# Weighing the values on two column tiles of 64 queries instead of four of 32

## The chip, the cores and the metric

The kernel runs on all 8 cores of one Trainium2 chip, two dies of four cores. Every core executes the same program on its own data, and there is no communication between them. The metric is the time on the device, in microseconds, of the slowest core. Before the change the median of three runs is 44.8 us (44.62 to 45.09).

## The reference

The input x is 4 batches of 1024 positions of 128 features. Three layers follow each other, each with a residual:

```
x = x + 0.5 * ffn(layernorm(x))       # fft along the features, a complex 128x128 matrix, inverse fft, real part, bias
x = x + attn(layernorm(x))            # retention, below
x = x + 0.5 * ffn(layernorm(x))
```

The middle layer is retention with 8 heads, keys of 16 and values of 32:

```
q, k, v, g = x@wq, (x@wk)*16**-0.5, x@wv, x@wg          # per head: q, k 16 wide, v 32 wide
qr, kr = rotary(q), rotary(k)
qk = einsum('bhik,bhjk->bhij', qr, kr) * mask           # mask: 0 above the diagonal, a decay per head below it
qk = qk / clip(abs(qk.sum(-1)), 1)
out = einsum('bhij,bhjd->bihd', qk, vr)                 # the values, weighed
out = out * rsqrt(mean(out*out, -1) + 1e-5)             # per head
return (silu(g) * out) @ wo
```

## The kernel before

**Tiling.** Each core has one half of one batch: 512 positions of its own (OWN = 4 chunks of CHUNK = 128), and, for the second half, the 512 positions before them (PRE = 4 chunks), of which it needs only one sum. All data are fp32. Decays are folded into scales of the values and into per-row floors, so inside a chunk the mask is only causal.

**Retention in chunks.** For a chunk t the output is the sum of two parts, both in one bank of PSUM, `ps_o[t]`, as 128 queries by 8 heads of 33 columns (VA = 33: 32 values and a column of ones, which gives the denominator):

- inside the chunk: `scores` (L835, its matmuls at L850) puts keys times queries into PSUM for two heads and two chunks at a time, on four row tiles of 32; VectorE applies the causal mask in `masked` (L557, the operation at L561) and writes `probs`, laid out with the keys on the partitions; `weigh(t)` (L855, matmuls at L865) multiplies them with the scaled values `v_aug`.
- from everything before the chunk: `across(t)` (L868, L871), one whole-array matmul of the queries `q_t[t]` with `state[t]`, 264 columns wide. The state lies in one PSUM bank: `state_before` (L820, matmuls at L824 and L825) starts it from the positions before, `state_on(t)` (L874, L881) adds a chunk on four column tiles of 32, and VectorE's `masked_state(t)` (L552, L555) copies it out.

**weigh.** `probs[:, t, h, i:i+32]` is the stationary operand, 128 keys by 32 queries; `v_aug[:, t, h, :]` is the moving one, 128 keys by 33 columns. The output goes to partitions i to i+32 of the bank, and those partitions are the column tile of the array. Four i make a head, 8 heads a chunk. The first head has `start=True`, which clears the flags of its partitions; the later heads write to other columns.

**What follows.** When `across(t)` is done, ScalarE squares the output (`squares`, L394, L396), VectorE sums the squares and builds the root's argument (`head_sums` L579, `denominators` L575, `head_weights` L585), ScalarE takes the root (`head_root`, L405), VectorE the inverse (`head_inverse`, L589), GpSimd scales the gates (`gates_scaled`, L263), and VectorE writes y (`heads_scaled`, L594). TensorE then transposes y (`y_transposed`, L893), adds the residual (L900), projects (L906), transposes again (L913) and applies the third layer's matrix (L917); VectorE finishes and SyncE's queue stores each chunk. A matmul or transpose from a helper stands in the profile with the line of the call.

**Order.** Everything is ordered by hand. Each engine has its list of calls, in which instructions run in order, and waits on semaphores. On TensorE the part around the change is (L953 to L970): scores(1), products_transposed (L817, L818), weigh(0), state_before, weigh(1), state_on(0), across(0), state_on(1), across(1), weigh(2), state_on(2), across(2), weigh(3), across(3), y_transposed(0), residual_added(0), y_transposed(1), residual_added(1), out_projection(0). `state_before` waits for ScalarE's copies L377 and L378 of what products_transposed wrote; `state_on(t)` and `across(t)` wait for `masked_state(t)`; weigh(2) and weigh(3) wait for the masked scores of the second pair. On VectorE the order is masked(1,1), masked_state(0), masked(1,2), masked_state(1), masked(1,3), then the sums. On ScalarE it is squares(0), squares(1), head_root(0), head_root(1), squares(2), head_root(2), squares(3), then the copies of the transposed y (L414) and x2 (L418). All loads from HBM have landed before this part.

Of the kernel before, what the change touches and what calls it, by code (L numbers as in the profile page):

```python
# [13 lines left out]
CHUNK = 128  # L14
# [5 lines left out]
VA = VAL + 1  # L20
# [28 lines left out]
def macaron_kernel(nc, w_ffn, fourier, x_first, x_second, x_third, x_before, bias_rows, w_qk, w_vg, w_out, table,  # L49
# [7 lines left out]
    with ctx:  # L57
        def sb(name, shape, dtype=fp32):
            return ctx.enter_context(nc.sbuf_tensor(name, shape, dtype))
# [47 lines left out]
        probs = sb("probs", [128, OWN, HEADS, CHUNK])  # L107
# [18 lines left out]
        ps_o, ps_yt, ps_x2t = [b4, b5, b6, b3], [b7, b0, b4, b5], [b7, b0, b4, b5]  # L126
# [583 lines left out]
        def _(pe):  # L710
            mm, transpose = nc.tensor.matmul, nc.tensor.transpose
# [143 lines left out]
            def weigh(t):  # L855

                pe.wait_ge(s_v, t + 1)
                if t == 0:
                    pe.wait_ge(s_sg, OWN)
                    pe.wait_ge(s_v_in, OWN)  # L860
                for h in range(HEADS):
                    if h % 2 == 0:
                        pe.wait_ge(s_p, HEAD_PAIRS * (t // 2) + h // 2 + 1)
                    for i in range(0, CHUNK, 32):
                        mm(ps_o[t][i:i + 32, h * VA:(h + 1) * VA], probs[:, t, h, i:i + 32],  # L865
                           v_aug[:, t, h, :], start=(h == 0), stop=True, skip_group_check=True)

            def across(t):  # L868
# [84 lines left out]
            scores(1)  # L953
            products_transposed()
            weigh(0)
            state_before()
            weigh(1)
            state_on(0)
            across(0)
            state_on(1)  # L960
            across(1)
            weigh(2)
            state_on(2)
            across(2)
# [87 lines left out]
```

## Time and profile before

| | us |
|---|---|
| median of 3 runs | 44.8 (44.62 to 45.09) |
| profiled execution, its own time | 44.46 |
| its span on the slowest core (core 5) | 42.7 |
| spans of the other cores | 41.0 to 42.1 |
| PE busy, PEld busy | 37.0 (87%), 25.2 (59%) |
| DVE, ACT, POOL busy | 27.4 (64%), 18.7 (44%), 20.8 (49%) |
| the chain that ended last, share on PE | 67% |

The span runs from the first to the last instruction of a core; what the profiled execution's own time has beyond it lies around the program. PE is TensorE's matmuls, PEld its weight loads, DVE VectorE, ACT ScalarE and POOL GpSimd. An fp32 matmul stands in the trace as two passes, each with a weight load and a matmul record; a transpose is one pass. The duration of a matmul record is longer than the time until the next one can start, since matmuls are pipelined, so the pace is read from the starts of neighbours, or from how long n of them last together less the duration of one.

### The profile page before, as it was taken

To read this page: it belongs to the slowest core of one execution; us is meant where nothing else is said; L and a number is where in the kernel's file an instruction comes from. 1 tells how busy PE (TensorE), PEld (TensorE's weight loads), DVE (VectorE), ACT (ScalarE), POOL (GpSimd) and SP (SyncE) were. 2 spreads that over 40 slices of the span, in tenths; PEclk is the share of its full clock that TensorE was granted. 3 is DMA by queue.
4 is the path that set the end of the run, shared out by engine and by line. 5 is a ranking of instruction groups with operands and counts; after the bars stand their busy time and mean duration, and the time that the engine had idled before them with its cause. 6 is when DMAs were issued, how large, how long until landed. Compare 5 with 4: busy or idle time off the path is not lost.

```text
span 42.7 us, 1266 instructions; the slowest of 8 cores (41.0 to 42.7 us)
## 1 busy us (share of the span) xinstructions
PE 37.0 (87%) x463; PEld 25.2 (59%) x463; DVE 27.4 (64%) x83; ACT 18.7 (44%) x53; POOL 20.8 (49%) x46
## 2 busy tenths in 40 slices
PE   2999995609999999999999799999999999999500
PEld 1333953208368765988464485866496789996300
DVE  0002018249640999979999981939999999857900
ACT  0058420051250037723874981790355286697200
POOL 4820007609924279999998998000008354525000
PEclk9999999999555999999999999999999999999999
DMA  0089388999994000000000000000000000002041
GB/s 0 2 282 235 120 114 302 285 332 288 335 336 155 9 0 0 0 0 0 0 0 15 8 0 8 0 15 0 0 0 15 0 0 8 0 0 61 2 137 45
DMA packets 2742, 3.32 MB, mean 78 GB/s; under 512 B 432, under 2 KB 1840, under 8 KB 2736
## 3 DMA queue, kind: packets, MB, share of 16 engines
q1 hardware_dynamic: 1728, 2.16, 17.1%
q10 hardware_dynamic: 1008, 1.09, 8.3%
q8 instruction: 3, 0.05, 0.5%
q14 instruction: 3, 0.02, 0.1%
HBM read 2.99 MB, written 0.26 MB: 76 GB/s over the span
## 4 chain that ended last, share of the span: by engine, by line
PE 67%; DMA 17%; SPq 3%; issue 2%; DVE 2%; DVEq 1%; ACT 1%
DMA x_own<-x_third 17%; PE bank L796 9%; PE bank L865 7%; PE bank L770 6%; PE bank L871 6%; PE bank L850 5%; PE bank L906 5%; PE bank L779 4%; PE bank L749 4%; PE bank L739 4%; PE bank L813 3%; PE bank L893 3%; PE bank L802 2%; PE bank L900 2%; PE bank L824 1%
## 5 line engine op out<-in xcount | busy, mean ns | idle before, releaser
L561 DVE TENSOR_TENSOR probs<-bank,cst 128x512 f32<-128x512 f32 x8 | 5.1, 679 | 1.1 <-PE bank L850 1.1
L263 POOL TENSOR_TENSOR og<-sg,rstd 128x256 f32<-128x256 f32 x3 | 1.9, 625 | 6.7 <-DVE rstd L589 6.5
L718 PE MATMUL bank<-const-bfloat16-1.0 128*128 128x512 bf16 x10 | 4.1, 544 | 0.8 <-PEq L1045 0.8
L796 PE MATMUL bank<-w_c,x1t_o 128*128 128x512 f32 x8 | 4.2, 606 | 0.0
L240 POOL TENSOR_TENSOR xb_o<-x_own,half_bias 128x256 f32<-128x256 f32 x2 | 1.4, 724 | 5.6 <-DVE half_bias L498 4.2
L362 ACT ACTIVATE v_aug<-bank,rs_2o 128x256 f32<-128x256 f32 x4 | 1.9, 473 | 3.0 <-PE bank L796 3.0
L865 PEld LDWEIGHTS bank<-v_aug,probs 128*32 128x32 f32 x256 | 2.6, 109 | 0.9 <-issue 0.7
L269 POOL TENSOR_TENSOR xb<-x,half_bias 128x128 f32<-128x128 f32 x4 | 2.0, 494 | 2.3 <-ACT x L418 2.3
L749 PE MATMUL bank<-wts,cst 128*128 128x256 f32 (+1 forms) x4 | 2.4, 694 | 0.8 <-DMA wts<-w_qk 0.8
L865 PE MATMUL bank<-v_aug,probs 128*32 128x33 f32 x256 | 3.1, 198 | 0.0
L770 PE MATMUL bank<-x1t_o,w_c 128*128 128x256 f32 x8 | 2.9, 505 | 0.0
L871 PE MATMUL bank<-state,qk_t 128*128 128x264 f32 x8 | 2.9, 438 | 0.0
L770 PEld LDWEIGHTS bank<-x1t_o,w_c 128*128 128x128 f32 x8 | 2.0, 262 | 1.3 <-issue 0.5
L535 DVE TENSOR_TENSOR term<-bank,turn 128x512 f32<-128x512 f32 x2 | 1.4, 692 | 1.9 <-PE bank L770 1.9
L494 DVE TENSOR_SCALAR neg_im<-front 128x128 f32<-128x128 f32 x1 | 0.2, 227 | 3.7 <-DMA front<-w_ffn 3.7
L718 PEld LDWEIGHTS bank<-const-bfloat16-1.0 128*128 128x128 bf16 x10 | 1.2, 124 | 2.2 <-issue 2.2
L343 ACT COPY w_c<-bank 128x256 f32<-128x256 f32 (+1 forms) x2 | 1.0, 479 | 3.5 <-PE bank L749 3.5
L330 ACT ACT_TABLE_LOAD x1 | 1.3, 1283 | 2.7 <-issue 2.7
L906 PE MATMUL bank<-wts,y_t 128*128 128x128 f32 x16 | 2.4, 284 | 0.0
L739 PE MATMUL bank<-m_c,x_own 128*128 128x128 f32 x8 | 1.4, 297 | 1.2 <-DMA x_own<-x_third 1.2
L385 ACT ACTIVATE q_eo<-qk_t,tab 128x256 f32<-128x256 f32 x4 | 1.8, 500 | 1.3 <-DVE qk_t L543 1.3
L223 POOL TENSOR_TENSOR v_aug<-v_aug,v_scale 128x264 f32<-128x264 f32 x4 | 2.4, 624 | 0.0
(119 smaller groups left out, 94.8 us busy)
## 6 DMA issues: line engine op xcount, KB each, us to landing
turn<-turns SPq DMA_DIRECT2D x2, 256.0 KB, 8.6
rope_p<-rope_before SPq DMA_DIRECT2D x1, 512.0 KB, 10.3
x_own<-x_third SPq DMA_DIRECT2D x1, 256.0 KB, 7.3
wts<-w_vg ACTq DMA_DIRECT2D x1, 256.0 KB, 7.5
x_pre<-x_before SPq DMA_DIRECT2D x1, 256.0 KB, 8.2
x_pre<-x_before ACTq DMA_DIRECT2D x1, 256.0 KB, 8.3
out<-res SPq DMA_DIRECT2D x4, 64.0 KB, 1.6
front<-fourier ACTq DMA_DIRECT2D x1, 128.0 KB, 3.1
```

Of the source, the lines that this page charges most:

```text
L223: tt(v_aug[:, t, :, :], v_aug[:, t, :, :], v_scale[:, t, :].rearrange("p (h o) -> p h o", o=1).to_broadcast([128, HEADS, VA]), ALU.mult).t ...
L269: tt(xb2[:, t, :], x2[:, t, :], half_bias[:], ALU.add).then_inc(s_xb2, 1)
L561: tt(probs[:, 2 * pair:2 * pair + 2, 2 * n:2 * n + 2, :], ps_sc[pair][n][:].rearrange("p (t h i) -> p t h i", t=2, h=2), cst[:, CAUSAL].re ...
L718: mm(ps[:], warm[:, 0:128], warm, start=True, stop=True)
L739: last = mm(ps[pair][:, n * D:(n + 1) * D], x[:, 2 * pair + n, D:2 * D], m_c[:], start=True, stop=True)
L749: mm(ps, cst[:, CENTER], wts[:, cols], start=True, stop=True).then_inc(s_wc_ps, 1)
L770: last = mm(ps_qk[pair][:, n * 256:(n + 1) * 256], w_c[:, cols], x1t_o[:, 2 * pair:2 * pair + 2, :], start=True, stop=True)
L796: mm(ps_vg[t][:], x1t_o[:, t, :], w_c[:, C_VG], start=True, stop=True).then_inc(s_vg_ps, 1)
L850: last = mm(ps_sc[pair][n][:, (t % 2) * 256:(t % 2 + 1) * 256], k_t[t][rows, :], q_eo[rows, t, :, :], start=True, stop=True)
L865: mm(ps_o[t][i:i + 32, h * VA:(h + 1) * VA], probs[:, t, h, i:i + 32], v_aug[:, t, h, :], start=(h == 0), stop=True, skip_group_check=True)
L871: mm(ps_o[t][:, 0:HEADS * VA], q_t[t], state[:, t, :], start=False, stop=True, skip_group_check=True).then_inc(s_o, 1)
L906: last = mm(ps_o[t][:, AFTER_O], y_t[:, t, n, :], wts[:, W_O.start + n * 128:W_O.start + (n + 1) * 128], start=False, stop=(n == 1), skip_ ...
```

## The change

`weigh` cuts the 128 queries of a head in two pieces of 64 instead of four of 32. The operands, the columns written and the order stay as they are; the loop has half as many iterations.

```
                 for h in range(HEADS):
                     if h % 2 == 0:
                         pe.wait_ge(s_p, HEAD_PAIRS * (t // 2) + h // 2 + 1)
-                    for i in range(0, CHUNK, 32):
-                        mm(ps_o[t][i:i + 32, h * VA:(h + 1) * VA], probs[:, t, h, i:i + 32],
+                    for i in range(0, CHUNK, 64):
+                        mm(ps_o[t][i:i + 64, h * VA:(h + 1) * VA], probs[:, t, h, i:i + 64],
                            v_aug[:, t, h, :], start=(h == 0), stop=True, skip_group_check=True)
```

## Rows read from the trace of the kernel before

**Rows 1.** Chain of waits, from 26.9 us: start, us, what
```profile
26.93 0.69 PE bank L865 x55
...
28.57 0.70 PE bank L865 x56
...
32.50 0.69 PE bank L865 x56
33.19 0.64 PE bank L871 x2
33.84 0.22 PE bank L893 x2
```

**Rows 2.** Longest waits of 26.8 to 35 us (total, times, longest), and busy time by engine
```profile
PEld bank L881 <- DVE state L555: 0.4, 1, 0.4
...
26.86:33.67 6.81, 6.81 (x293) 4.92 (x293) 5.88 (x19) 3.50 (x9) 1.26 (x2) 1.00 0.02 5
```

**Rows 3.** Page: granted clock in 40 slices, tenths; spans and mean granted clock by core
```profile
PEclk9999999999555999999999999999999999999999
...
core 5: 42.7 us, clock 0.960
```

**Rows 4.** Groups by line, 26 to 34 us: count, busy us, mean ns, idle before
```profile
L865 PE MATMUL bank<-v_aug,probs 128*32 128x33 f32 x256 | 3.1, 198 | 0.0
...
L865 PEld LDWEIGHTS bank<-v_aug,probs 128*32 128x32 f32 x256 | 2.6, 109 | 0.9 <-issue 0.7 <-POOL v_aug L223 0.2
```

**Rows 5.** Timeline of PE, 26.5 to 34 us: start, us together, what
```profile
26.86 0.76 PE L865 MATMUL bank<-v_aug,probs 128*32 128x33 f32 x64
...
30.92 0.77 PE L865 MATMUL bank<-v_aug,probs 128*32 128x33 f32 x64
31.53 0.32 PE L881 MATMUL bank<-v_aug,k_row 128*32 128x66 f32 x8
```

**Rows 6.** Two transposing passes over 128 columns: timeline of PE, and their group's mean
```profile
33.67 0.38 PE L893 MATMUL bank<-cst,y 128*128 128x128 f32 x2
...
L893 PE MATMUL bank<-cst,y 128*128 128x128 f32 x2 | 0.4, 272 | 0.0
```

**Rows 7.** Timeline of PEld at 28.2 us, and line 825: durations min/median/max
```profile
28.18 0.29 PEld L825 LDWEIGHTS bank<-ones_row,k_sum 1*128 1x128 f32 x2 [0.33 <-issue]
...
L825 PEld LDWEIGHTS bank<-ones_row,k_sum x2: 181/182/184, 28.2 to 28.3; 1*128 1x128 f32 x2
L825 PE MATMUL bank<-ones_row,k_sum x2: 251/262/272, 28.2 to 28.3; 1*128 1x8 f32 x2
```

**Rows 8.** Loads of the scores, timeline of PEld; line 865 by windows: PE, then PEld
```profile
25.41 0.31 PEld L850 LDWEIGHTS bank<-q_eo,qk_t 32*128 32x128 f32 x8
...
26.86:26.95 0.09, 0.09 (x9) 0.09 (x13) 1.00 0.00 0
```

**Rows 9.** Timelines of PE in short stretches at 30.9 and 31.5 us
```profile
30.61 0.39 PE L871 MATMUL bank<-state,qk_t 128*128 128x264 f32 x1
...
31.34 0.35 PE L865 MATMUL bank<-v_aug,probs 128*32 128x33 f32 x18
```

**Rows 10.** Timelines of DVE and ACT, 25.5 to 43 us
```profile
28.60 0.43 DVE L555 TENSOR_TENSOR state<-bank,tab 128x264 f32<-128x264 f32 x1 [0.73 <-PE bank L825]
...
29.89 0.68 DVE L561 TENSOR_TENSOR probs<-bank,cst 128x512 f32<-128x512 f32 x1
...
33.82 0.42 DVE L594 TENSOR_TENSOR y<-bank,og 128x256 f32<-128x256 f32 x1
...
27.13 0.25 ACT L378 COPY k_sum<-bank 1x128 f32<-1x128 f32 x1
...
34.05 0.37 ACT L396 ACTIVATE osq<-bank 128x264 f32<-128x264 f32 x1
34.32 0.82 ACT L414 COPY y_t<-bank 128x256 f32<-128x256 f32 x2
```

## The prediction

> **What bounds the kernel now.** I read the chain of waits first. In the stage that the change touches it stays on TensorE: the four calls of `weigh` stand in it with 0.69 to 0.70 us each, and from weigh(0) to across(3) and the first transpose of y every piece is a PE piece, with no wait on another engine between them (four pieces of `weigh`, of which three stand in [rows 1]). What to see is that the pieces follow each other without a hole: time added to `weigh` has no obvious place to vanish. The list of waits says the same from the other side: the longest wait of PE's loads on VectorE is that of state_on(0), and it is one of a load that could be issued early, while weigh(1)'s matmuls still run; the 0.2 us put down to GpSimd's v_aug stand before weigh(0), where the chain has the transposes of PE itself; PE was busy through the whole stretch at a granted clock of 1.00, which is the 2.4 GHz level [rows 2]. So I take the clock as unchanged. It is core 5 that sets the time, with 42.7 us and a mean clock of 0.960; its half-speed slices, 13 to 15 of 40, end at 16.0 us, long before `weigh` [rows 3].
>
> **What a weigh costs now.** The groups show 256 records of the matmul and 256 of the weight load, mean 198 and 109 ns [rows 4]: 128 matmuls, each in two passes, so 64 passes per call. A call lasts 0.76 us in the timeline [rows 5]; less the last pass's own 0.20 this is 0.56 us from first to last start. Four passes, one per column tile of 32, make a round, 16 rounds: 0.56/15 = 37 ns per round. What sets 37 ns? Two prices are needed.
>
> The stream: two passes over 128 moving columns last 0.38 us together and 0.272 us alone, so the second began 0.108 us later, 0.84 ns per column [rows 6]. 33 columns are 28 ns.
>
> The load: the two weight loads of the ones product are 128 columns wide, and only 8 columns are streamed between them. Together they last 0.29 us, alone 0.182, so the second began 0.108 us after the first: a load also takes 0.84 ns per column [rows 7]. This holds for one tile. Tiles load beside each other: in the scores eight loads of 128 columns on four row tiles fit in 0.31 us, where one after the other they would take eight times 0.108; and in the first 0.09 us of weigh(0) 13 loads of 32 columns had begun, 0.35 us' worth at 27 ns each [rows 8].
>
> So now the load of a tile (32 columns, 27 ns) and its stream (28 ns) are balanced, run beside each other, and 9 ns per round come on top.
>
> **The change, part by part.** It removes half of the loads and half of the matmuls of `weigh`: 16 matmuls per call, 32 passes, on two column tiles. No instruction of another engine, no DMA, no wait and no bank is moved; the outputs are the same rows and columns of the same banks. Streaming is not reduced: each tile still takes one stream of 33 columns per head and pass, 16 rounds, 28 ns each. The load is doubled: 64 columns on one tile, 54 ns, and it can't hide behind 28 ns of stream. The trace has no 64-column load; its price is bounded by the 32-column ones (27 ns) and the 128-column one (108 ns). I take 54, since the whole-array load shows one column after the other, and tiles load beside each other but show no faster load within a tile. A round becomes 54 ns, plus 0 to 9: I take 57, because only two passes are begun in it instead of four. A call is then 15 x 57 = 0.86 us instead of 0.56: +0.30 (0.25 at 54 ns, 0.39 at 63). Four calls: **+1.2 us** (1.0 to 1.55).
>
> Then there is the change of tiling. across(1) streams 264 columns in its last pass, 0.22 us from 30.61, to 30.83; weigh(2) starts at 30.92: 0.09 us empty between a whole-array matmul and a column tile of 32. Between weigh(2) and state_on(2), both on tiles of 32, the last pass begins at 31.34 + 0.35 - 0.20 = 31.49, its 28 ns end at 31.52, and the next starts at 31.53 [rows 5, 9]. With `weigh` on tiles of 64, the state_on calls behind it stay on tiles of 32, so the seams weigh(1) to state_on(0) and weigh(2) to state_on(2) become such a change. No row shows 64 to 32; bounds are 0 and 0.12 (0.09 plus the 27 ns load that is now loaded ahead). I take 0.10 each, as at the seam measured: **+0.2** (0 to 0.24). The Trainium skill, TensorEngine Tiling (Array Packing), section Key Properties, has a rule against this change: another tiling mode, as opposed to another tile of the same mode, drains TensorE. By it both seams pay; with tiles of equal mode they would not. The two seams in the trace agree with it.
>
> On PE: +1.2 + 0.2 = +1.4 us by across(3).
>
> **What takes some of it up.** weigh(0) to state_before: ScalarE's copy of k_sum ends at 27.38 [rows 10], before PE is through weigh(0) at 26.93 + 0.69 = 27.62 [rows 1], so all of +0.30 goes through. masked_state(0) moves with it (28.60 to 28.90), weigh(1) by twice as much, so the wait of state_on(0) is gone and PE's own time rules; that wait was 0.02 us beyond weigh(1)'s end, worth nothing. The last masked scores, 29.89 to 30.57 on VectorE [rows 10], are queued behind masked_state(1), which now comes about 0.65 late: they end at about 31.2, and weigh(2) would start at 30.92 + 0.7 = 31.6. Covered with 0.4 us to spare.
> Behind across(3) ScalarE had some slack: across(3) ended at 33.19 + 0.64 = 33.83 [rows 1], but squares(3) began at 34.05, because head_root(2) stood before it, and y_t's copies followed at 34.32 [rows 10]. Now squares(3) begins at 33.83 + 0.05 + 1.4 = 35.28, late by 1.23. The copy of y_t(0), and with it out_projection(0), is late by as much. VectorE's head_sums(3) hangs on the same squares. heads_scaled(1), at 33.82 [rows 10], hangs on across(2), which is 1.1 late, and y_transposed(1) no longer waits for it. Nothing behind it is earlier than that, and the tail up to the last store is one chain through PE, ScalarE and VectorE: +1.2 us at the end.
>
> **Sum.** The profiled execution took 44.46 us; +1.2 is 45.7. It lies 0.34 under the median of the three runs, 44.8, on which I put the forecast: **46.0 us**.
>
> **Rivals.**
> (a) It ends on the other side: the number of instructions sets the pace, and a 64-column tile is loaded as fast as a 32-column one. For it: the 9 ns per round over the balanced 27 and 28; two loads of 32 do run beside each other on neighbouring strips. Against it: one load of 128 columns crosses four such strips and still takes 108 ns. A round falls from 37 to 28 to 32 ns, a call from 0.56 to 0.42 to 0.48. It decides if a 64-column load takes under 37 ns. Little of the gain is kept: state_on(0) waits for masked_state(0), which moves only with weigh(0), the seams take 0.1 twice, and VectorE is dense behind it. -0.3 us, 44.5.
> A rule of the Trainium skill speaks for this rival: TensorE: Matmul & The Clock Gate, section Back-to-back issue gap, puts a floor of about 25 ns under each small matmul. By it a call would fall from 64 x 25 = 1.6 to 0.8 us. The trace shows 64 passes in 0.56 us, so across tiles the floor does not hold, and measurement decides.
> (b) The time is added on PE but mostly hidden, because VectorE, also dense from 28.6 on, sets the tail: +0.4, 45.2. Against it: the chain has no VectorE piece there.
> (c) Load and stream of a 64-column tile don't run beside each other: 54 + 28 = 82 ns per round, a call 1.23, +0.67 four times, with the seams and less ScalarE's slack +2.7: 47.5. Against it: with tiles of 32, 37 ns per round is less than 27 + 28.
>
> **Chances and range.** Forecast 0.74, (a) 0.17, (b) 0.03, (c) 0.06. The forecast's own range is 45.4 (54 ns per round, no seams) to 46.6 (63 ns, both seams, and the scatter of the runs). With (a) and (c) outside it 0.23 would be left out, so the range goes down to 44.5, the middle of (a): **44.5 to 46.6**. A measurement of this kernel tells about 1%, 0.45 us, from no change. Faster than 44.35 is the best quarter of (a): 0.04. Within 1%: the rest of (a), (b), and 0.02 of the forecast's lower end, 0.18. Slower: 0.78.
>
> **What would show it.** In the trace after: 128 loads and 128 matmul passes of `weigh`, loads near 135 ns each instead of 109 (32 columns more at 0.84), a call near 1.05 us long in the timeline instead of 0.76, pieces of about 1.0 in the chain. A gap of 0.1 us between weigh(2) and state_on(2). squares(3) starting as soon as across(3) ends. The forecast is wrong if calls last under 0.75 us (then (a)), if they last 1.0 and the end has not moved (b), or if a granted clock under 1.00 shows in the stage on several cores.

## The result: slower by 3 to 5%, and what the profile after shows

The changed kernel's first four runs have a median of 46.5 us (46.25 to 47.76), against 44.95 for the kernel before in the same comparison: a ratio of 1.039 [1.031, 1.047]. Two later comparisons, of 7 and 6 runs, gave 1.048 [1.034, 1.061] and 1.053 [1.044, 1.062]. The change is slower, as forecast, but by more: 44.95 x 1.039 is 46.7 us, a tenth above the range of 44.5 to 46.6, and the later ratios lie further out. (Ratios compare undisturbed runs only; the medians are over all.)

The profiled execution took 46.25 us, with a span of 44.5 on core 4. Its chain of waits around `weigh` (start, us, what):

```profile
25.68 1.06 PE bank L865 x32
...
27.67 1.05 PE bank L865 x32
28.73 0.25 PE bank L881 x8
...
30.52 1.06 PE bank L865 x32
31.57 0.25 PE bank L881 x8
...
32.47 1.06 PE bank L865 x32
...
34.17 0.22 PE bank L893 x2
```

The pieces of `weigh` have grown from 0.69 or 0.70 [rows 1] to 1.06 us, though they hold half as many instructions. The chain is still on TensorE throughout: nothing has taken up the added time. The groups of the same stage (count, busy us, mean ns, idle before):

```profile
L865 PE MATMUL bank<-v_aug,probs 128*64 128x33 f32 x128 | 4.5, 224 | 0.0
L865 PEld LDWEIGHTS bank<-v_aug,probs 128*64 128x64 f32 x128 | 4.1, 138 | 0.9 <-issue 0.7 <-POOL v_aug L223 0.2
```

A load lasts 138 ns instead of 109 [rows 4]: 29 ns more for 32 columns more. The timeline of PE on core 4 (start, us together, what; the last line is TensorE's last work):

```profile
25.61 1.13 PE L865 MATMUL bank<-v_aug,probs 128*64 128x33 f32 x32
...
30.45 1.13 PE L865 MATMUL bank<-v_aug,probs 128*64 128x33 f32 x32
31.50 0.32 PE L881 MATMUL bank<-v_aug,k_row 128*32 128x66 f32 x8
...
34.01 0.38 PE L893 MATMUL bank<-cst,y 128*128 128x128 f32 x2
...
39.48 0.82 PE L917 MATMUL bank<-m_c,x2t 128*128 128x128 f32 x4
```

A call is 0.903 us from first to last start (1.13 less the last pass's 0.22, from the records' nanoseconds), where it was 0.569 [rows 5]: +0.335. Within it the first round takes 79 ns and the 14 behind it 58.4 ns each; before, these were 52 and 34.5 ns on average. The 37 ns of the prediction and the 60 ns that 0.90/15 gives are means that contain the longer first round. I call **the stage** the time from the start of weigh(0) to the start of y_transposed(0). It is 34.01 - 25.61 = 8.40 us; before it was 33.67 - 26.86 = 6.81 [rows 5, 6]. It is the same on all 8 cores within 0.02 before the change, and within 0.01 in all three profiled executions after it, so it is the measure of what follows. Behind it, from y_transposed(0) to TensorE's last matmul, 6.30 us are left of 6.45: 0.15 is given back. **TensorE's part is 1.59 - 0.15 = +1.44 us.**

The stage's +1.59 is made of four calls (4 x 0.335 = 1.34), the two seams from `weigh` to `state_on` (0.22), 0.03 more each behind weigh(0) and weigh(3), and 0.02 less of waiting for masked_state(0). TensorE's part is 3.2% of 44.95, at the lower end of the first interval and below both later ones. Something more happens at the end of some cores. From TensorE's last matmul to the end of the core it was 2.6 to 2.8 us on all cores before. After the change it is 2.6 on five cores, and 3.9, 4.2 and 3.2 on cores 1, 4 and 5. Core 4 is the slowest, and it did not reach the end of TensorE's work late: that was at 40.30, and at 41.74 on core 7. In this execution the late ends cost little all the same, since core 7, which is not late behind TensorE, ends at 44.4 of 44.5.

### The profile page after: what moved, and what is told of

Read it like the earlier page. It is cut to its first block, busy times and chain, and to the rows that moved or that the text cites. A ratio compares the mean times of both kernels' runs of the same rounds, so it can differ in the third digit from the quotient of the medians.

```text
span 44.5 us, 1010 instructions; the slowest of 8 cores (42.7 to 44.5 us)
## 1 busy us (share of the span) xinstructions
PE 37.1 (83%) x335; PEld 26.0 (58%) x335; DVE 27.3 (61%) x83; ACT 18.8 (42%) x53; POOL 20.9 (47%) x46
## 4 chain that ended last, share of the span: by engine, by line
PE 58%; DMA 18%; DVE 8%; issue 5%; DVEq 1%; ACT 1%
DMA x_pre<-x_before 18%; PE bank L865 9%; PE bank L718 7%; PE bank L871 6%; PE bank L850 5%; PE bank L906 5%; PE bank L796 4%; PE bank L813 3%; DVE x_p L514 2%; PE bank L802 2%; PE bank L900 2%; PE bank L893 2%; PE bank L779 2%; PE bank L881 2%; PE bank L824 1%
## 5 line engine op out<-in xcount | busy, mean ns | idle before, releaser
L865 PEld LDWEIGHTS bank<-v_aug,probs 128*64 128x64 f32 x128 | 4.1, 138 | 0.9 <-issue 0.7
L865 PE MATMUL bank<-v_aug,probs 128*64 128x33 f32 x128 | 4.5, 224 | 0.0
L396 ACT ACTIVATE osq<-bank 128x264 f32<-128x264 f32 x4 | 1.6, 391 | 3.2 <-PE bank L871 3.2
L555 DVE TENSOR_TENSOR state<-bank,tab 128x264 f32<-128x264 f32 x4 | 1.7, 430 | 1.5 <-PE bank L825 1.1
L368 ACT ACTIVATE sg<-bank,rs_2o 128x256 f32<-128x256 f32 x4 | 1.9, 478 | 1.1 <-PE bank L796 1.1
L850 PE MATMUL bank<-q_eo,qk_t 32*128 32x256 f32 x32 | 2.3, 400 | 0.0
L749 PE MATMUL bank<-wts,cst 128*128 128x256 f32 (+1 forms) x4 | 1.7, 505 | 0.6 <-DMA wts<-w_qk 0.6
L739 PEld LDWEIGHTS bank<-m_c,x_own 128*128 128x128 f32 x8 | 1.0, 190 | 1.9 <-issue 1.5
```

Of the source, the lines that this page charges most:

```text
L739: last = mm(ps[pair][:, n * D:(n + 1) * D], x[:, 2 * pair + n, D:2 * D], m_c[:], start=True, stop=True)
L850: last = mm(ps_sc[pair][n][:, (t % 2) * 256:(t % 2 + 1) * 256], k_t[t][rows, :], q_eo[rows, t, :, :], start=True, stop=True)
L865: mm(ps_o[t][i:i + 64, h * VA:(h + 1) * VA], probs[:, t, h, i:i + 64], v_aug[:, t, h, :], start=(h == 0), stop=True, skip_group_check=True)
```

## The experiments

**Is it the load that sets the pace? Load 48 columns instead of 64.** The last 16 queries of each 64 are left out.

```
-   mm(ps_o[t][i:i + 64, h * VA:(h + 1) * VA], probs[:, t, h, i:i + 64],
+   mm(ps_o[t][i:i + 48, h * VA:(h + 1) * VA], probs[:, t, h, i:i + 48],
```

> The changed kernel, but each matmul of weigh loads only the first 48 of its 64 queries (the other 16 of each 64 aren't computed). The tiles remain the ones of 64, and the counts and the streams stay. Theory L: a round is 48 x 0.84 + 4 = 44 to 45 ns instead of 58, a call 0.2 us shorter, the stage 7.55 to 7.65 us. Rival F (a fixed price of a round on 64-column tiles): 58 ns and 8.40 us. Rival C (load and stream partly one after the other): between them.

Timeline of PE of this kernel, core 0:

```profile
26.86 0.91 PE L865 MATMUL bank<-v_aug,probs 128*48 128x33 f32 x32
...
34.41 0.38 PE L893 MATMUL bank<-cst,y 128*128 128x128 f32 x2
```

From first to last start a call is 0.20 us shorter, and the stage is 7.55 us, on every core. A round behind the first takes 45.0 ns instead of 58.4: 13.4 ns less for 16 columns, which is 0.84 ns per column. Both widths have the same 4.6 ns on top of the load's price. Theory L's value was met; a fixed price of a round would have left 8.40.

**Stream 16 columns instead of 33, on tiles of 64 and on tiles of 32.** The other 17 columns of each head are left out. The same edit in the changed kernel and in the kernel before:

```
-   mm(ps_o[t][i:i + 64, h * VA:(h + 1) * VA], ..., v_aug[:, t, h, :], ...
+   mm(ps_o[t][i:i + 64, h * VA:h * VA + 16], ..., v_aug[:, t, h, 0:16], ...
```

> The changed kernel, but each matmul of weigh streams 16 instead of 33 columns of the values (the other 17 of each head aren't weighed). Loads and counts stay. Theory L: the stream was hidden, the round stays at 58 ns and the stage at 8.40 within 0.07. Rival C (load and stream partly one after the other): the round falls by up to the 14 ns that the stream loses, to 44, and the stage to 7.6. Rival F: 58 ns.

> The kernel before (four tiles of 32), but each matmul of weigh streams 16 instead of 33 columns (the other 17 of each head aren't weighed). It asks what the 37 ns of a round are. If the load of 27 ns plus some 4 ns sets it, a round is 31 to 33 ns, a call 0.1 us shorter at most. If the stream of 28 ns set it, the load takes its place and nothing is gained beyond that. If the beginning of instructions sets it (four passes of 8 to 9 ns each), it stays at 33 to 37 and the stage at 6.82.

Changed kernel with 16 columns (core 2):

```profile
26.19 1.11 PE L865 MATMUL bank<-v_aug,probs 128*64 128x16 f32 x32
...
34.54 0.38 PE L893 MATMUL bank<-cst,y 128*128 128x128 f32 x2
```

Kernel before with 16 columns (core 2):

```profile
26.52 0.74 PE L865 MATMUL bank<-v_aug,probs 128*32 128x16 f32 x64
...
33.27 0.38 PE L893 MATMUL bank<-cst,y 128*128 128x128 f32 x2
```

On tiles of 64 the stage is 8.34 to 8.35 us: half the stream is worth 14 ns a call, all of it in the last pass (17 columns), which nothing hides, and from first to last start a call is 0.903 us as before. The stream was hidden under the load. Together with the 48-column run this settles the pace: it is the load. On tiles of 32 the stage is 6.74 to 6.75 instead of 6.81 to 6.83, 0.02 a call, and a round behind the first takes about 1 ns less, of the 14 that the stream lost. So the stream didn't set the pace before either. What did is not shown. Had it been the load with some 4 ns on top, the expectation had a round at 31 to 33 ns; it stayed at 37 by the expectation's measure (0.554/15), the value it gave for the beginning of four passes. No run here varies the load on tiles of 32.

**Is a change of tile width paid for? state_on on tiles of 64, with weigh on 64 and with weigh on 32.**

```
-   for n in range(HEAD_PAIRS):
-       rows, cols = slice(32 * n, 32 * n + 32), slice(2 * n * VA, (2 * n + 2) * VA)
-       last = mm(ps_st[rows, cols], k_row[:, t, 32 * n:32 * n + 32], v_aug[:, t, 2 * n:2 * n + 2, :],
+   for n in range(2):
+       rows, cols = slice(64 * n, 64 * n + 64), slice(4 * n * VA, (4 * n + 4) * VA)
+       last = mm(ps_st[rows, cols], k_row[:, t, 64 * n:64 * n + 64], v_aug[:, t, 4 * n:4 * n + 4, :],
```

> The changed kernel, with state_on also on two column tiles of 64 (two matmuls of 132 columns instead of four of 66; what it writes beside the blocks is masked away). Theory S (a change of tile width empties the array): the gap between weigh(2) and state_on(2), 0.12 us from the end of the last stream of 28 ns, falls to 0.01 to 0.03. state_on itself gets longer, by about 0.09 us (two streams of 110 ns on a tile instead of two of 55). The stage stays at 8.40 within 0.1. Rival: the gap is a matter of the 64-column tile itself; then it stays at 0.12 and the stage is 8.65.

> The kernel before, with state_on alone on two column tiles of 64 (two matmuls of 132 columns instead of four of 66; what it writes beside the blocks is masked away), weigh unchanged on 32. Theory S (a change of tile width empties the array): now the seam weigh(2) to state_on(2) has a gap of about 0.12 us after the last stream instead of 0.01, and state_on is 0.09 longer each time; the stage is 6.82 + 3 x 0.09 + 0.12 (+0.1 at weigh(1) if it isn't under the wait for the state) = 7.2 to 7.3. Rival (no price for a seam from 32 to 64): the gap stays at 0.01, the stage is 7.1.

weigh on 64, state_on on 64 (core 0):

```profile
31.72 1.13 PE L865 MATMUL bank<-v_aug,probs 128*64 128x33 f32 x32
32.68 0.42 PE L881 MATMUL bank<-v_aug,k_row 128*64 128x132 f32 x4
```

weigh on 32, state_on on 64 (core 1):

```profile
30.98 0.76 PE L865 MATMUL bank<-v_aug,probs 128*32 128x33 f32 x64
31.67 0.45 PE L881 MATMUL bank<-v_aug,k_row 128*64 128x132 f32 x4
```

The seam is read from the end of the last stream (the last pass's start + 28 ns) to the first start of state_on; the gaps are from the records' nanoseconds:

| weigh | state_on | last stream ends | state_on starts | gap | stage |
|---|---|---|---|---|---|
| 32 | 32 (before) | 31.52 | 31.53 | 0.02 | 6.81 |
| 64 | 32 (changed) | 31.38 | 31.50 | 0.12 | 8.40 |
| 64 | 64 | 32.66 | 32.68 | 0.02 | 8.53 |
| 32 | 64 | 31.57 | 31.67 | 0.10 | 7.33 |

Equal widths follow each other at once, unequal ones pay 0.1 us, in both directions. (The seam behind tiles of 64 is 27 ns longer than the one behind tiles of 32, and the 48-column run has 0.11 there: that is the price of the longer last load, at 0.84 ns per column, and it stands behind weigh(0) and weigh(3) too.) The rule of the Trainium skill that the prediction used (TensorEngine Tiling (Array Packing), Key Properties: another mode drains TensorE, another tile of the same mode doesn't) agrees with all four rows. It is no gain here to make state_on wide too: it gets longer by more than the two seams are worth, and the stage grows by 0.13.

**Half of the change.** weigh(0) and weigh(1) on tiles of 64, weigh(2) and weigh(3) on 32.

```
-   for i in range(0, CHUNK, 32):
-       mm(ps_o[t][i:i + 32, ...], probs[:, t, h, i:i + 32],
+   for i in range(0, CHUNK, 32 if t > 1 else 64):
+       n = 32 if t > 1 else 64
+       mm(ps_o[t][i:i + n, ...], probs[:, t, h, i:i + n],
```

> Half of the change: weigh(0) and weigh(1) on tiles of 64, weigh(2) and weigh(3) on tiles of 32. Theory L with seams: 2 x 0.34 and one seam of 0.11: the stage is 6.82 + 0.79 = 7.6 us, and the end is later by 0.65 to 0.8, a ratio near 1.016. Rival (the first two calls have slack behind them, VectorE's masks and states): the stage is under 7.3.

The stage is 7.60 us on six cores of the profiled execution, half of the way from 6.81 to 8.40. The ratio is 1.014 [0.997, 1.031], too wide to add anything. The first two calls have no slack behind them. On cores 2 and 4 the stage is 8.60 and 8.34 us: after 42 of the 64 passes of weigh(3) TensorE begins nothing for 1.0 and 0.7 us, and the trace shows no wait on another engine there, only "issue". Both cores had a granted clock of 0.5 from 10.3 to 13.9 us, but 1.00 in the stage. Their last code transfer (below) begins at 36.0 and 36.3 us, that of the other six at 33.1 to 34.5. Why they stop is open.

**The late ends: are they chance? The changed kernel again.** Nothing edited.

> The changed kernel once more, with more rounds. Theory L (the load of a 64-column tile sets the pace): the stage from weigh(0) to the first transpose of y is 8.40 us again instead of 6.82, the tail behind it 6.30 instead of 6.45, so TensorE's part is 1.4 us longer; the ratio comes out near 1.032 (1.4/44.8), under the 1.039 of the first measurement, if the late ends of cores 1, 4 and 5 (3.2 to 4.2 us from the last matmul to the end instead of 2.6) were chance. Rival T (the late ends belong to the change): the ratio stays at 1.039 and some cores again take over 3 us from the last matmul to the end.

The stage is 8.40 and the tail 6.30 us again on all cores. The ratio of 1.048 is with rival T; the other half of what T expected failed, as no core of this profiled execution took over 3 us from its last matmul to its end. The spans of all executions say more. Let the median core be the median of all core spans of a kernel in one comparison. Over all three comparisons of the changed kernel, 28 of 136 core spans are more than 1 us above it, and they fall in 12 of 17 executions; of the kernel before it is 6 of 240, in 5 of 30. The median core went from 42.0 or 42.1 to between 43.6 and 43.85. A long span is not always a late end: here core 3 has a span of 44.6 us because its weigh(0) began at 27.32, with 2.6 us behind its last matmul. By the last matmul, 6 of 24 profiled cores of the changed kernel are late, three in the first execution, none in this one and three in the third, below. The slowest core is what is timed, so the late ends count only where they make it slower: 0.15 us in the first execution, nothing in this one and 1.4 in the third.

What is late on such a core? Its last wait is for the stores. SyncE's queue on core 4 of the changed kernel:

```profile
SPq L57 <- DMA out<-res: 2.8, 1, 2.8
```

On core 0 of the same execution:

```profile
SPq L57 <- DMA out<-res: 1.3, 1, 1.3
```

And the transfers of core 4 between 41.8 and 43 us, by queue (packets, MB, share of 16 engines over the 1.2 us):

```profile
q1 hardware_dynamic: 132, 0.06, 17.5%
q8 instruction: 1, 0.02, 4.9%
```

One packet of q8, which moves instructions, stands among the last store's packets: 16 KB, 4.9% of 16 x 1.2 us, that is 0.94 us of one DMA engine's time. The store's packets are small, 512 bytes in some 27 ns each; all but 18 of them had begun by 42.1, and those 18 came one by one from 42.9 to 43.6, from the code packet's end on. Over the 14 profiled executions (112 cores) twelve cores took over 3 us from TensorE's last matmul to their end. All twelve have such a packet, 0.9 to 2.0 us long, in the time of their last stores; in eleven it began 0.9 to 1.7 us after the last matmul, and in the one with 3.2 us it is 2.0 us long and began 1.4 us before it. No other core has one that begins in those 0.9 to 1.7 us. In the kernel before, q8's packets begin at 20.3 to 22.5, 26.8 to 28.5 and 30.6 to 33.1 us, and another is seen on one core only, at 43.2, after that core's end. In the three profiled executions of the changed kernel they begin at 20.2 to 22.8 and 29.1 to 32.1, and then, on 22 of 24 cores, between 38.8 and 45.5.

**Does the length of TensorE's program place that transfer?** The changed kernel with 48 waits ahead of its first matmul, the changed kernel as a control, and the version with state_on on 64, six executions each on one chip.

```
+   for _ in range(48):
+       pe.wait_ge(s_tiny, 1)
    keep_warm(WARM)
```

> The changed kernel with 48 waits that are already satisfied put ahead of TensorE's first matmul: nothing moves in the work, only TensorE's program is longer again. In the traces so far every core with over 3 us from its last matmul to its end (six of them, all in the changed kernel or in its 16-column variant) has a 16 KB transfer of the instruction queue, 0.9 to 2.0 us long, at 39.7 to 42.0 us, in the last stores; no core without one there is late. Theory Q (the shorter program moves the last code transfer into the stores): here that transfer comes earlier or not at all, no core takes over 3 us behind its last matmul, and the ratio to the kernel before is 1.032 to 1.036, nearer to the 1.42 us of TensorE's part than the changed kernel's own. Rival N (the late ends have to do with the changed weigh itself, or with chance): late ends as often as in the changed kernel (15 of 88 core spans over 1 us above the median core), and a ratio of 1.04 to 1.05.

> The changed kernel once more beside the padded one, on the same chip, as its control. Both theories: ratio 1.035 to 1.048, and some 15% of the core spans over 1 us above the median core; the stage 8.40 us again. Theory Q: wherever a core is late in the profiled execution, a code transfer lies in its last stores.

> The changed kernel with state_on on two tiles of 64, in more rounds. Its stage is 0.12 us longer than the changed kernel's, but its TensorE program is six matmuls shorter still, and its one profiled execution had no code transfer in the stores on any of 8 cores. Theory Q: hardly a core is late, and the ratio is 1.035, not above the changed kernel's own in spite of the longer stage. Rival N: late ends as often as in the changed kernel, and 0.1 us slower than it.

| kernel | stage | late cores in the profile | code transfer after 38 us | core spans over 1 us above the median core | ratio to before |
|---|---|---|---|---|---|
| changed | 8.40 | 3 of 8 | 7 of 8 cores | 13 of 48 | 1.053 [1.044, 1.062] |
| changed, padded | 8.40 | 3 of 8 | 8 of 8 | 6 of 48 | 1.044 [1.033, 1.056] |
| changed, state_on on 64 | 8.53 | 0 of 8 | 0 of 8 | 4 of 48 | 1.030 [1.018, 1.042] |

First the control's transfers on core 7 between 41.5 and 43.5 us, then those of core 7 of the kernel with state_on on 64 between 40 and 44 (by queue; for the stores the time from issue to landing):

```profile
q1 hardware_dynamic: 331, 0.15, 25.5%
q8 instruction: 1, 0.02, 5.0%
...
out<-res SPq DMA_DIRECT2D x1, 64.0 KB, 3.4
```

```profile
q1 hardware_dynamic: 432, 0.20, 16.7%
...
out<-res SPq DMA_DIRECT2D x3, 64.0 KB, 1.6
```

With the code packet a store took 3.4 us to land, without it 1.6. The version with state_on on 64 is the telling one: its stage is 0.13 us longer, yet it is faster than the changed kernel, 46.52 against 46.98 us in the median, and its 16 cores in two executions have no code transfer after 38 us. Its 1.030 agrees with what TensorE's part alone gives: (1.44 + 0.13)/45.07 = 3.5%, within the interval.

The padded kernel is a miss for the simple form of theory Q. The 48 waits neither removed the transfer nor brought it ahead of the stores: it begins at 39.6 to 43.6 on seven cores, at 44.8 on the eighth, and three cores are late by it. They also delayed TensorE's start (weigh(0) begins at 26.2 to 27.4 us instead of 25.7 to 26.5), so its time isn't a clean measure.

The other profiled executions speak against the length as the rule. The 48-column kernel has exactly as many instructions as the changed one, 335 matmul passes among them, and a code transfer after 38 us on one core of 8, where the changed kernel has it on 22 of 24 and the 16-column kernel on 6 of 8. The kernel before has 463 passes and such a transfer on one core of 8; its two reordered versions below, equally long, have one on all 8, from 37.4 us on. So kernels of one length differ as much as kernels of different length. What twelve cores of twelve show is that a late end comes with a code packet in the last stores; that the packet causes it is read from the order of the packets and not tested alone. What places it, and which engine's code it is, stays open.

**A faster order for the kernel before?** The seams cost 0.1 us each, so in the kernel before weigh(3) was moved ahead of across(2), which leaves weigh(2), state_on(2) and weigh(3) on tiles of one width and the two `across` together.

> The kernel before with weigh(3) moved ahead of across(2), so that weigh(2), state_on(2) and weigh(3) follow each other on tiles of 32, and across(2) and across(3) on the whole array. Theory S: two seams of 0.1 and a load of 0.11 that isn't loaded ahead go away, the stage is 6.5 us instead of 6.82. What comes of it at the end: 0.1 to 0.3 faster if y's transposes follow; 0 to 0.3 slower if the squares of chunk 2, 0.5 later, hold up VectorE, which sums them before it writes y(1).

The stage is 6.50 us on three cores, as expected, 0.31 shorter. On the other five it is 6.63 to 6.65: there TensorE begins weigh(3) about 0.15 us later behind state_on(2), again with no wait on another engine shown. On those five the last code transfer begins at 43.4 us or later, on the three at 37.4 to 39.3; a link is not shown. Then, on core 4 of this kernel:

```profile
34.56 0.44 PE L893 MATMUL bank<-cst,y 128*128 128x128 f32 x2 [0.73 <-DVE y L594]
```

y_transposed(1) waits 0.73 us for VectorE, whose sums of chunk 2 come later and stand ahead of y(1). The ratio is 1.017 [1.004, 1.030]: no gain, and probably a small loss. The second try also moves heads_scaled(1) ahead of those sums:

> The kernel before with weigh(3) ahead of across(2), as in the order tried before, and on VectorE heads_scaled(1) ahead of the sums of chunk 2. In that earlier order y_transposed(1) stood behind VectorE's sums of chunk 2, which came later. Theory: y(1) is written at once when the gates are there, TensorE's stall between the transposes goes away, and the end is 0.1 to 0.2 us earlier than that of the kernel before, ratio 0.996 to 1.000. Rival: heads_scaled(1) now waits for GpSimd's gates with the sums of chunk 2 behind it, and the end is 0.2 to 0.4 us later.

The stage is 6.50 on one core and 6.63 or 6.64 on the others, but from y_transposed(0) to the last matmul it is 7.4 to 7.5 us instead of 6.45 (7.17 in the first try). On core 5 out_projection(0) waits 0.88 us for ScalarE's copy of y, where it was ready at once before. VectorE waits 0.33 us for GpSimd's gates ahead of y(1), with the sums of chunk 2 behind it. The ratio is 1.030 [1.018, 1.042], with the expectation's rival, but by more than its 0.2 to 0.4 us. In both tries the time won in the stage is lost behind it, where a chain through ScalarE, VectorE and GpSimd hangs on across(2). No version tried beats the kernel before.

## Why the prediction was wrong in size

- **The load as the bound of a 64-column tile: right.** 138 ns per load were measured where the prediction said near 135, and 48 columns gave the time in between.
- **The pace of a round: mis-sized.** This is the term of the sum that failed. The prediction took 57 ns for every round and 0.86 us per call. Measured are 0.903 us: 58.4 ns per round, and 79 ns for the first one, which the prediction had no term for. Against the true 0.569 before, that is +0.335 per call instead of +0.30, 1.34 in all instead of 1.2; it was inside the bounds given. The reason given for a low value, that only two passes begin per round, had no row behind it.
- **The seams: right.** 0.10 each forecast, 0.11 more each measured (0.125 less 0.016), and shown in both directions. The 27 ns of the longer last load stand behind weigh(0) and weigh(3) too, where the prediction had no term: 0.05 us.
- **ScalarE's slack behind across(3): right.** 0.17 forecast (1.4 late becomes 1.23), 0.15 measured.
- **TensorE's part** came to +1.44 instead of +1.2, so 46.2 on the median of 44.8: inside the range. From the forecast of 46.0 to the 46.7 of the result, 0.24 is this, 0.15 is that the kernel before was at 44.95 in the comparison and not at 44.8, and 0.3 is left. The range had little room for that: the upper bounds of its own terms (1.55 + 0.24 - 0.17) end at 46.4, so 0.2 was left for the scatter of the runs. (The lower end of the forecast's own range, 54 ns and no seams, comes to 44.8 + 1.0 - 0.17 = 45.6 by the same terms, where the prediction has 45.4.)
- **A step that wasn't there: the end of the cores.** The end of the program was taken as it stood, "one chain through PE, ScalarE and VectorE", with the stores behind it at their old time. The part on the change said that no DMA is moved. That holds for the kernel's own transfers, but not for the ones that bring its code, of which the page of before lists three on q8. With them 6 of 24 profiled cores end 0.6 to 1.7 us late. In the first comparison the 0.3 us left are within the noise, as its interval begins at 1.031 and TensorE's part gives 1.032; in the two later ones 0.7 and 1.0 us are left, and TensorE's part alone lies below their intervals. The late ends are the one cause found for that; how much of it they make is known only for the three profiled executions (0.15, 0 and 1.4 us).
- **The rivals.** (a), a faster load, (b), hidden time, and (c), load and stream one after the other, are all refuted by the stage: 0.90 us per call, +1.59 in the stage, and no effect of the stream's length. The floor of about 25 ns per matmul, for which (a) cited the Trainium skill (TensorE: Matmul & The Clock Gate, Back-to-back issue gap), doesn't hold across column tiles before the change, with 64 passes in 0.57 us; on two tiles 32 passes in 0.90 us are 29 ns each, just above it, but with 48 columns loaded they are 23 ns each, below it: there it is the load.
- **The clock** was 1.00 in the stage on core 4, as assumed:

```profile
25.61:34.01 8.40, 8.40 (x166) 6.44 (x166) 6.52 (x22) 3.70 (x10) 1.26 (x2) 1.00 0.01 2
```

The means of 0.97 to 0.99 that most cores show after the change come from behind TensorE's last matmul, where the clock has no work to slow: on core 4 the page's clock digits are 755 in the last three of 40 slices and 9 in all others.

## What to carry to other kernels

Splitting the stationary side over column tiles divides the time of its loads, since tiles load beside each other and a load costs 0.84 ns per column of its own tile (48 and 64 columns here). Where the moving side is about as short as a tile is wide (33 columns here), halving the number of instructions by widening the tiles doubles the load on each, and here a call took 0.90 us instead of 0.57. Compare, per tile, the load's columns with the stream's columns before merging matmuls, and count each change of tile width between neighbours on TensorE, which cost 0.1 us here. After any change of TensorE's program, a reordering too, look in the profile at where the code transfers (the queue marked "instruction") fall, above all whether one meets the last stores.

## What was not expected of the hardware

- Where one 16 KB code packet, 0.9 to 2.0 us long, began 0.9 to 1.7 us after TensorE's last matmul, among stores of 512-byte packets, a core's end was 1.3 to 1.9 us late; one of 2.0 us that began before it went with 0.6 us. A few of the store's packets come only after it, and the end waits for them; that they stand behind it on one DMA engine is how I read it, as the trace shows the packets by queue.
- The round on two column tiles was 58.4 ns for a load of 54 and 45.0 for a load of 40: 4.6 and 4.7 ns more than the load's price per column. On four tiles of 32 it was 34.5 ns on average for a load of 27, 7.6 more.
- With no wait shown, TensorE stood still for 1.0 and 0.7 us inside weigh(3) on two cores of the half-changed kernel.
